# Summing the results on VectorE, putting the last routed block first and halving it, and multiplying whole f32 operands in the second shared product of nine pairs

**Trace summary.** One profiled execution on the slowest core, in us unless ns is written; L12 is line 12 of the kernel. 1 busy time (PEld: TensorE's weight loads), 2 busy tenths in 40 slices (PEclk: granted clock), 3 DMA queues, 4 the chain that ended last, 5 costly groups with the idle time before them and its releaser, 6 DMA issues.

```text
span 447.4 us, 11574 instructions
## 1 busy us (share of the span) xinstructions
PE 417.8 (93%) x3048; PEld 384.1 (86%) x3049; DVE 340.2 (76%) x1015; ACT 253.3 (57%) x596; POOL 256.8 (57%) x294
## 2 busy tenths in 40 slices
PE   4779999999999999699999999999999999997892
PEld 4679999999999988478888888888888888997882
DVE  2577888887788778478777777877778775679993
ACT  2647887777777863534544445454454536456670
POOL 3831455664566667705666666666666668325662
PEclk9989999999999999999999999999999999998997
DMA  7443685566555535522333333333333332599723
GB/s 231 124 143 119 200 262 182 188 194 205 181 185 156 193 127 176 184 72 80 111 116 107 94 94 106 110 113 94 94 105 109 111 101 94 177 389 330 259 99 114
DMA packets 48507, 68.54 MB, mean 153 GB/s; under 512 B 6597, under 2 KB 33487, under 8 KB 48344
## 3 DMA queue, kind: packets, MB, share of 16 engines
q1 hardware_dynamic: 41656, 49.95, 35.9%
q0 software_dynamic: 6528, 17.90, 11.7%
q10 hardware_dynamic: 288, 0.26, 0.2%
HBM read 39.70 MB, written 28.39 MB: 152 GB/s over the span
## 4 chain that ended last, share of the span: by engine, by line
PE 77%; DVE 9%; DMA 4%; issue 3%; SPq 3%; ACT 1%; POOL 1%; DVEq 0%; POOLq 0%; ACTq 0%
PE bank L1274 63%; PE bank L1300 12%; DVE yg L1214 2%; DVE hidl L1050 2%; DMA xg<-normed 2%; DMA xg<-sorted_x 1%; DMA wstage<-in_L_xattn_Wk 1%; DVE hid L1044 1%; DVE xgl L1035 1%; SPq L361 1%; PE bank L1368 1%; SPq L447 1%; SPq L362 1%; DMA routed<-yb,dest_ring 1%; PE bank L1292 0%
## 5 line engine op out<-in xcount | busy, mean ns | idle before, releaser
L613 POOL TENSOR_TENSOR yb<-yb,y_bias 128x256 f32<-128x256 f32 x72 | 52.8, 751 | 57.7 <-ACT yb L636 57.6
L618 POOL DMA_INDIRECT routed<-yb,dest_ring x72 | 70.4, 977 | 17.5 <-issue 11.5
L585 POOL DMA_INDIRECT sorted_x<-xn,slot_ring x64 | 63.2, 988 | 18.6 <-issue 17.2
L836 ACT ACTIVATE hb<-hb 128x256 f32<-128x256 f32 x72 | 29.8, 413 | 77.0 <-DVE hb L1237 77.0
L1274 PE MATMUL bank<-rw1h,xgl 128*128 x144 | 60.6, 421 | 0.2 <-issue 0.2
L1237 DVE TENSOR_TENSOR hb<-bank,h_bias 128x512 f32<-128x512 f32 x72 | 49.4, 690 | 12.5 <-PE bank L1274 11.6
L1274 PE MATMUL bank<-rw1l,xgh 128*128 x144 | 57.4, 398 | 0.0
L1274 PE MATMUL bank<-rw1h,xgh 128*128 x144 | 57.1, 397 | 0.0
L1274 PE MATMUL bank<-rw2h,hidl 128*128 x144 | 43.3, 301 | 0.5 <-issue 0.5
L628 POOL TENSOR_TENSOR yg<-yg 128x512 f32<-128x512 f32 x16 | 26.3, 1655 | 29.4 <-ACT yg L636 25.9
L1225 DVE TENSOR_TENSOR xgl<-bank,xgh 128x512 fp32r<-128x512 f32 x36 | 24.9, 691 | 22.6 <-ACT xgh L636 22.6
(11 more groups left out here) (217 smaller groups left out, 1392.6 us busy)
## 6 DMA issues: line engine op xcount, KB each, us to landing
xg<-sorted_x SPq DMA_DIRECT2D x72, 129.0 KB, 2.1
yg<-routed SPq DMA_DIRECT2D x16, 512.0 KB, 6.7
xr<-in_x SPq DMA_DIRECT2D x16, 256.0 KB, 2.9
cx<-in_ctx SPq DMA_DIRECT2D x16, 256.0 KB, 3.0
wstage<-in_L_ffn_rw SPq DMA_DIRECT2D x16, 256.0 KB, 2.8
normed<-xn2T SPq DMA_DIRECT2D x16, 256.0 KB
xg<-normed SPq DMA_DIRECT2D x16, 256.0 KB, 4.1
out<-yg SPq DMA_DIRECT2D x16, 256.0 KB, 2.3
```

Source lines behind the costliest of these rows:

```text
L585: nc.gpsimd.indirect_dma_start(out=sorted_x, out_offset=bass.IndirectOffsetOnAxis(ap=slot_ring[:, q.mod(2), n:n + 1], axis=0), in_=xn2[:, ...
L613: nc.gpsimd.tensor_tensor(yb[:, j.mod(2), a, :], yb[:, j.mod(2), a, :], row_of(y_bias, experts[a]), ALU.add).then_inc(S["yb_biased"], 1)
L618: nc.gpsimd.indirect_dma_start(out=routed, out_offset=bass.IndirectOffsetOnAxis(ap=dest_ring[:, j.mod(4), a:a + 1], axis=0), in_=yb[:, j.m ...
L836: nc.scalar.activation(hb[:, a, 0:F], hb[:, a, 0:F], ACT.Silu).then_inc(gated[a], 1)
```

**Timings so far.**

| | before |
|---|---|
| median of 3 executions | 449.8 us (447.37 to 450.36) |
| the profiled execution's own time | 449.12 us |
| its span in the profile | 447.4 us |
| TensorE busy | 417.8 us (93%) |
| TensorE weight load busy | 384.1 us (86%) |
| VectorE busy | 340.2 us (76%) |
| GpSimd busy | 256.8 us (57%) |
| ScalarE busy | 253.3 us (57%) |
| mean granted TensorE clock | 0.982 of full speed |

**Reference program.**

```python
x = x + xattn(layernorm(x), ctx_1024, Wq, Wk, Wv, Wp, bp)
h = layernorm(x)
# the shared expert, for every token
hs = h @ sw1[0] + sb1[0]                     # 256 -> 512
a, b = split(hs, 2)
shared = (silu(a) * b) @ sw2[0] + sb2[0]     # 256 -> 256
# the routed experts: of 8, each token uses 2
probs = softmax(h @ gate_w + gate_b)
topk_probs, topk_idx = top_k(probs, 2)
hr = h @ rw1[e] + rb1[e]                     # for the experts e of the token
routed = sum over its two experts of topk_prob * (swiglu(hr) @ rw2[e] + rb2[e])
return x + shared + routed
```

**Modification.**

- GpSimd's sums of the two weighted results go to VectorE, as the last operations of each of its steps. Combining is spread over steps 7 to 15 instead of 8 to 16.
- In the last two steps of phase B no whole shared pair is computed any more; only half of the first product of pair 4 stands ahead of the last block's second product. The shared steps of pairs 4 and 5 come after the last block.
- The last block has one half instead of two: with 8 experts, 64 full halves and at most 7 partly filled ones can occur, so the 72nd half never holds a row.
- For pairs 7 to 15 the second shared product multiplies whole f32 operands (`hid_whole`, `sw2_whole`) once instead of three f32r products, so ScalarE's high part and VectorE's remainder of the hidden values fall away there.
- Pairs 6 to 15 are loaded into buffers of their own (`cx_rest`), and the results of all pairs are requested in a row after the last store to `routed`. The last pair's result is stored in two parts.
- Ahead of phase B, SyncE writes four instead of six of the padding rows (ScalarE the other four), the bias load of GpSimd is requested some steps later, and parts of pair 0's shared product and one remainder of pair 1 are moved within the end of phase A.

```diff
--- before
+++ after
+    NEAR = EARLY + 2
+    WHOLE = 7
...
+            sw2_whole = after_experts.enter_context(nc.sbuf_tensor("sw2_whole", [P, KF, C], f32))
+            hid_whole = after_experts.enter_context(nc.sbuf_tensor("hid_whole", [P, 2, KF, BR], f32))
+            cx_rest = after_experts.enter_context(nc.sbuf_tensor("cx_rest", [P, PAIRS - NEAR, KC * BR], f32))
...
+        def result_of(q, t0, t1=None):
+
+            if q == PAIRS - 1 and t0 == 1:
+                return banks[0][:, 0:C]
+            return C_Y[q % 2][:, t0 * C:(t0 + 1 if t1 is None else t1) * C]
...
-        def c_step(s):
-
-            return s.offset - BLOCKS + EARLY
-
-        combined = {8: (0, 1), 9: (2, 10), 10: (3, 11), 11: (4, 12), 12: (5, 13), 13: (6, 14), 14: (7, 15),
-                    15: (8,), 16: (9,)}
+        def halves_of(j):
+
+            return 1 if j.r is None and j.offset == BLOCKS - 1 else 2
+
+        def rows_of(t, n, k=2):
+
+            return t.rearrange("p (k r) -> p k r", k=k)[:, :, 0:n * P]
+
+        def normed_of(q):
+
+            return cxT[:, q % 2] if q < NEAR else cx_rest[:, q - NEAR]
+
+        combined = {7: (0, 1), 8: (2, 10), 9: (3, 11), 10: (4, 12), 11: (5, 13), 12: (6, 14), 13: (7, 15),
+                    14: (8,), 15: (9,)}
+        group = {q: (sorted(combined).index(s), 16 * len(combined[s])) for s in combined for q in combined[s]}
         y_order = [q for s in sorted(combined) for q in combined[s]]
         assert sorted(y_order) == list(range(PAIRS))
+        y_loaded = by_parity("y_loaded", len(combined))
...
-        SP_PADS = E - 2
+        SP_PADS = E // 2
...
-                    for a in range(2):
+                    for a in range(halves_of(j)):
...
+                if s.r is None and s.offset == 0:
+                    sp.wait_ge(S["w_lo"], E * KC)
+                    sp.wait_ge(S["gate_ps"], PAIRS)
+                    sp.dma_start(y_bias[:], rb2.rearrange("(a e) c -> a e c", a=1).broadcast_to((P, E, C)))\
+                        .then_inc(S["y_bias_loaded"], 16)
 
             for s in (-3, -2):
                 step(At(s))
-            sp.wait_ge(S["w_lo"], E * KC)
-            sp.wait_ge(S["gate_ps"], PAIRS)
-            sp.dma_start(y_bias[:], rb2.rearrange("(a e) c -> a e c", a=1).broadcast_to((P, E, C)))\
-                .then_inc(S["y_bias_loaded"], 16)
             steps_b(sp, step)
 
             for q in (EARLY, EARLY + 1):
                 sp.wait_ge(S["rows_lo"], BLOCKS - 1 + q - EARLY)
                 sp.wait_ge(S["dest_made"], BLOCKS - 1 + q - EARLY)
                 load_normed(q)
-            for q in (EARLY + 2, EARLY + 3, EARLY + 4):
-                sp.wait_ge(S["c_lo"], q - 1)
-                load_normed(q)
+            sp.wait_ge(S["yb_ps"], BLOCKS)
+            sp.dma_start(sw2_whole[:], sw2[0].rearrange("(k p) c -> p k c", p=P)).then_inc(S["whole_loaded"], 16)
+            for q in range(NEAR, PAIRS):
+                sp.dma_start(cx_rest[:, q - NEAR], normed[q]).then_inc(c_rest_loaded[q >= NEAR + 2], 16)
 
             for i in range(2):
-                sp.wait_ge(y_stored[i], 32 * ((BLOCKS + 1 - i) // 2))
+                sp.wait_ge(y_stored[i], 16 * sum(halves_of(At(j)) for j in range(i, BLOCKS, 2)))
...
+                    .then_inc(y_loaded[group[q][0]], 16)
...
-            for q in y_order[:2]:
+            for q in y_order:
                 load_y(q)
-            ahead = 2
-            for s in range(EARLY + 2, PAIRS + 2):
-                if EARLY + 4 < s + 2 < PAIRS:
-                    sp.wait_ge(S["c_lo"], s + 1)
-                    load_normed(s + 2)
-                for q in y_order[ahead:ahead + 2]:
-                    load_y(q)
-                ahead += 2
-                for q in combined.get(s - 1, ()):
+            for s in range(EARLY, PAIRS):
+                for q in combined.get(s, ()):
                     if q < PRE:
                         store_out(q)
-                if s - 2 >= PRE:
-                    store_out(s - 2)
-            sp.wait_ge(S["out_stored"], 16 * PAIRS)
+                if s - 1 >= PRE:
+                    store_out(s - 1)
+            q = PAIRS - 1
+            for t in range(2):
+                sp.wait_ge(S["c_final"], q + 1 - PRE + t)
+                sp.dma_start(out[2 * q + t], yg_of(q, 0)[:, t, :]).then_inc(S["out_stored"], 16)
+            sp.wait_ge(S["out_stored"], 16 * (PAIRS + 1))
...
             steps_b(pool, step)
-
-            for n, q in enumerate(y_order):
-                pool.wait_ge(S["c_weighted"], n + 1)
-                pool.wait_ge(S["c_added"], n + 1)
-                nc.gpsimd.tensor_tensor(yg_of(q, 0), yg_of(q, 0), yg_of(q, 1), ALU.add).then_inc(S["c_out"], 1)
-
...
             def c_high(q):
-                act.wait_ge(c_loaded[q % 2], 16 * (q // 2 + 1))
+                if q < NEAR:
+                    act.wait_ge(c_loaded[q % 2], 16 * (q // 2 + 1))
+                else:
+                    act.wait_ge(c_rest_loaded[q >= NEAR + 2], 16 * (2 if q < NEAR + 2 else PAIRS - NEAR - 2))
...
-                copy(flat(cxh[:, q % 2]), cxT[:, q % 2]).then_inc(S["c_hi"], 1)
+                copy(flat(cxh[:, q % 2]), normed_of(q)).then_inc(S["c_hi"], 1)
...
-                if EARLY <= s + 1 < PAIRS:
+                if EARLY < s < PAIRS - 1:
                     c_high(s + 1)
                 if EARLY <= s < PAIRS:
                     c_gate(s, 0)
                     c_gate(s, 1)
                 if EARLY <= s < PAIRS:
-                    c_hidden_high(s, 0)
-                    c_hidden_high(s, 1)
+                    if s < WHOLE:
+                        c_hidden_high(s, 0)
+                        c_hidden_high(s, 1)
                 for q in combined.get(s, ()):
-                    act.wait_ge(y_loaded[q], 16)
+                    act.wait_ge(y_loaded[group[q][0]], group[q][1])
...
-                if s.r is None and s.offset >= BLOCKS - 1:
-                    shared_step(c_step(s))
+                    n = halves_of(j)
+                    copy(yb[:, j.mod(2), 0:n].rearrange("p a c -> p (a c)"), B_YB[:, 0:n * C]).then_inc(S["yb_sb"], 1)
+                if s.r is None and s.offset in (BLOCKS - 1, BLOCKS):
+                    c_high(EARLY + s.offset - BLOCKS + 1)
...
-            for s in range(EARLY + 2, PAIRS + 2):
+            for s in range(EARLY, PAIRS + 2):
                 shared_step(s)
...
-                    c_low(1)
...
                 if f == 0:
-                    wait(dve, S["c_hid_lo"], q)
+                    wait(dve, S["c_hid_lo"], min(q, WHOLE))
                     if q == EARLY:
                         dve.wait_ge(S["hidT_ps"], BLOCKS)
-                nc.vector.scalar_tensor_tensor(chid[:, f], C_H[q % 2][f][:, 2 * P:4 * P], sb1_s[:, KF + f:KF + f + 1],
+                    if q >= WHOLE:
+                        dve.wait_ge(S["yb_ps"], BLOCKS)
+                        wait(dve, S["c_y_ps"], q - 1)
+                to = chid[:, f] if q < WHOLE else hid_whole[:, q % 2, f]
+                nc.vector.scalar_tensor_tensor(to, C_H[q % 2][f][:, 2 * P:4 * P], sb1_s[:, KF + f:KF + f + 1],
                                                cgate[:, f], ALU.add, ALU.mult).then_inc(c_hid[f], 1)
...
+                c_low(1)
...
@@ -1196,17 +1221,19 @@
                     c_base(s - 2)
                 if PRE <= s - 2:
                     q = s - 2
-                    dve.wait_ge(S["c_y_ps"], q + 1)
                     dve.wait_ge(S["c_out"], y_order.index(q) + 1)
-                    nc.vector.tensor_tensor(yg_of(q, 0), C_Y[q % 2][:].rearrange("p (t c) -> p t c", t=2), yg_of(q, 0),
-                                            ALU.add).then_inc(S["c_final"], 1)
-                if EARLY <= s + 1 < PAIRS:
+                    for t0, t1 in ((0, 2),) if q < PAIRS - 1 else ((0, 1), (1, 2)):
+                        dve.wait_ge(S["c_y_ps"], q + 1 + t0)
+                        y0 = yg_of(q, 0)[:, t0:t1, :]
+                        result = result_of(q, t0, t1).rearrange("p (t c) -> p t c", c=C)
+                        nc.vector.tensor_tensor(y0, result, y0, ALU.add).then_inc(S["c_final"], 1)
+                if EARLY < s < PAIRS - 1:
                     c_low(s + 1)
                 if EARLY <= s < PAIRS:
                     c_hidden(s, 0)
                     c_hidden(s, 1)
                 for q in combined.get(s, ()):
-                    dve.wait_ge(y_loaded[q], 16)
+                    dve.wait_ge(y_loaded[group[q][0]], group[q][1])
                     if q < PRE:
                         dve.wait_ge(S["c_base"], q + 1)
                     for t in range(2):
...
                     last.then_inc(S["c_added"], 1)
-                if EARLY <= s < PAIRS:
...
                     wait(dve, h_ps[1], j.v - 1)
-                    nc.vector.tensor_tensor(flat(xgl[:, j.mod(2)]), B_ROWS[j.mod(2)][:],
-                                            flat(xgh[:, j.mod(2)]), ALU.subtract).then_inc(S["rows_lo"], 1)
-                    for a in range(2):
```

(78 more changed lines are left out.)

16 lines of the change are left out of this document (7 added, 9 removed).

**After the run.** Change in run time: -2.9%.

| | before | after |
|---|---|---|
| median | 449.8 us (447.37 to 450.36) | 435.9 us (434.89 to 436.09) |
| span in the profile | 447.4 us | 434.2 us |
| VectorE busy | 340.2 us | 334.7 us |
| GpSimd busy | 256.8 us | 227.6 us |
| TensorE busy | 417.8 us (93%) | 412.4 us (95%) |

The ratio is 0.9705, 95% interval 0.9666 to 0.9743: 3% faster, 13.9 us by the medians.

The account below looks back on a forecast made before the run. VectorE was taken as the limit from the last routed block on. About 6 us from earlier results, 5 to 6 us from lighter steps and 1 us before the blocks made 12 us: 438 us, between 433 and 444.

Parts of the forecast that it names:

- the earlier results: From the last routed block on: last store lands near 380 us instead of 386.6, combining starts a step earlier; about 6 us.
- the start of the blocks: Before the first block: pads and the late bias load together gain 1 us.
- The lighter steps: VectorE's combining steps: without GpSimd's sums and two hidden remainders, about 0.8 us less each, 5 to 6 us over seven.
- The short durations: VectorE's combining without GpSimd's sums: remainder 0.60 us instead of 0.917, weighted add about 0.44 us instead of 0.593.
- The whole operands on TensorE: TensorE's combining steps: one whole product replaces three split ones per half; unpriced, should stay just under VectorE's period.
- The strongest way to the other side: Short durations do not return, sixteen VectorE sums cost 1 us each, whole-operand products take longer; ends at 452 us.

**Why the prediction was right, and where its sum was not.**

I forecast 438 us and 435.9 us came, inside the range. The direction and the place were right; of the three terms of the sum one was right, one was wrong and one stays open, and a term of 3 us was missing. That the total came so near is partly luck: the earlier results gave some 2 us instead of 6, and 3 us at the end of the program, which the sum left out, and 3 us instead of 1 us at the start of the blocks, whose cause is open, made up for it. The main cause, by the runs: **VectorE's combining step fell from about 5.5 us to 4.77 us, just under TensorE's, because GpSimd no longer works beside it and nine pairs have no hidden remainders, and only both together do this; and the program no longer ends with GpSimd.** From ScalarE's copy of the last block's result to the end of the span the kernel before took 68.1 us and the changed one 60.2 us: 4.9 us less in the shared steps, 3.0 us less behind the last addition. With the sums back on GpSimd and three f32r products in all pairs, and all else as changed, it was 68.6 us again, and the kernel took 446.2 us. So these two measures make 8 of the 13.2 us of span; the other 5.2 us lie ahead of that copy, 3.0 us of them already at the tenth block.

- **The lighter steps (forecast 0.8 us per step, 5 to 6 us in all): right.** Before, six steps that combine took 33.0 us (400.2 to 433.2 us between VectorE's additions of the shared result), 5.5 us each; after, 28.6 us, 4.77 us each. The shared steps as a whole became 4.9 us shorter. The short durations came back as assumed: four weighted adds 1.67 us, the remainder 0.69 us, where beside GpSimd's sums, with otherwise the same kernel, they were 2.69 and 1.44 us. (The row that I took for a remainder alone, 0.60 us at 400.80 us, is a part of one that took 1.18 us beside GpSimd's sum; 0.60 us from one start to the next was right all the same.) Which operations stretched can be read from their operands: those with both tensors in SBUF did, the addition to the residual with one operand in PSUM took 0.68 us either way. The Trainium skill says just this in "SBUF — State Buffer", section "Who interferes with whom": a VectorE instruction with two SBUF inputs contends with a GpSimd instruction that reads SBUF, one with at most one SBUF input, outside its two-port modes, does not. The trace agrees, by these numbers.
- **What the sum left out: TensorE behind VectorE.** With the sums back on GpSimd alone VectorE's step was 5.37 us and the shared steps 2.7 us longer; with the three f32r products alone 5.44 us and 4.4 us; with both the shared steps were 5.5 us longer, less than the two added up. With both put back the step was 5.4 us as well: neither measure alone shortens VectorE's step (what else separates the three losses is not taken apart). TensorE's own step is 4.83 us (408.00 to 412.83 us from one second product to the next), so either measure put back lets VectorE set the pace, and the step falls only with both: TensorE then runs 358 matmuls in 49.99 us without a gap. Behind some of its gaps it ran at the lower of its two clock levels (granted 0.50 from 410 to 412 us with both put back, behind a gap of 2.1 us, and the same in the kernel before from 408 to 410 us, behind one of 2.3 us), behind others not (1.00 with both put back, behind a gap of 2.5 us up to 396.81 us, and 1.00 throughout the combining steps with the three f32r products alone, whose gaps are up to 1.4 us). The unbroken run has neither the gaps nor the lower clock; the forecast did not count that.
- **The whole operands on TensorE (forecast: just under VectorE's step): nearly.** A half of the second product takes TensorE 0.98 us from whole operands (408.00 to 408.98 us with its bias) and 0.82 us from three f32r products. TensorE is now level with VectorE, or 0.06 us above. Whole operands cost TensorE 0.3 us per step; they pay because they take two remainders off VectorE.
- **The earlier results (forecast 6 us): the step that failed.** I had the last store to `routed` land near 380 us and the combining start as much earlier. The last block's product did end 5.5 us earlier, but 3.0 us of that are there at the tenth block; the fewer matmuls of the last blocks are worth some 2 us, not 6. And the loads of the ten later pairs now go out at the same moment, 2.6 MB on the same DMA engines. The scatters to `routed` from 372 to 392 us, before and after (the last figure is the median from issue to landing, us):

```profile
routed<-yb,dest_ring POOLq DMA_INDIRECT x6, 2.4
```

```profile
routed<-yb,dest_ring POOLq DMA_INDIRECT x4, 5.8
```

SyncE, which waits for the last one, requested the first results at 384.9 us, against 386.7 us before: 1.8 us earlier, not 6. VectorE's first weighing began 7.8 us earlier even so (390.11 against 397.95 us), but the end does not hang on it: TensorE's last unbroken run starts at 381.44 us, when the pair loads are there, and the only wait for results behind that is one of 0.5 us on ScalarE. With the never-used half put back the kernel took 438.7 us, 2.8 us more; in the trace 0.9 us of this are the half's, 0.8 us are there before any edited block. With the first shared products of pairs 4 and 5 put ahead of the last block again it took 443.3 us; 3.7 us of that lie between the last block and the last stretch, since nothing then covers the 5 us in which the later pairs are loaded. That loss belongs to the new loads: before, the pairs' buffers were free sooner, and the loads did not wait for the last block. That kernel also shows what the loads do to a scatter: they go out later there, and the two scatters ahead of them landed in 2.4 us each, the one beside them in 6.7 us.
- **The end of the program (not forecast): 3 us.** Before, the span ended 6.55 us after GpSimd's last sum, though the last store had landed some 3 us ahead of that; after, GpSimd has finished at 379 us and the span ends with the last store. By this the late end costs 3 us: 5.4 us from the last addition to the end of the span before, 2.3 us after. With only the last two sums put on GpSimd, with all steps undisturbed, the kernel took 441.2 us, and the span ended 6.45 us behind GpSimd's last instruction.
- **The start of the blocks (forecast 1 us): not settled.** The first steady block starts 2.8 us earlier in the trace after, 3.0 us by the tenth block. The load that shared the DMA with the bias load, 3.35 us before, takes 2.08 us now; but six kernels that differ from the changed one only behind that point are 0.8 to 3.3 us behind it at the tenth block, so the whole gain lies within what kernels with the same start differ by. A lower granted clock goes with the two largest of these differences (0.68 and 0.58 from 188 to 192 us, for 3.3 and 2.5 us), not with all: one is 1.8 us with a granted clock of 1.00 there.

The strongest way to the other side, that sixteen sums on VectorE would cost 1 us each and the short durations would not return, did not happen: a sum takes 0.69 us, 0.60 us from one start to the next.

**What to carry to other kernels.**

Moving an operation from GpSimd to a saturated VectorE can make VectorE faster: here its step fell from 5.37 to 4.77 us where the hidden remainders were gone, and stayed at 5.4 us where they were not. So count what GpSimd's operation stretches beside it, by operands (two in SBUF or one in PSUM), before counting what is added. When two engines are nearly level, compare their whole steps: a measure on one of them pays only until the other sets the pace, and what then counts is that the pacing engine runs without gaps. And when a store is to come earlier, look at which transfers are released by the same event, and whether anything on the longest chain waits for that store at all.

**What the runs showed of the hardware.**

- The span ends 6.44 to 6.55 us after GpSimd's last instruction in four kernels in which GpSimd works to the end; in the changed kernel, whose GpSimd has finished 55 us earlier, it ends within about 0.4 us of the landing of the last store. What GpSimd does in that time no trace shows.
- A 128x256 product of whole f32 operands, in two instructions, took TensorE about 0.43 us ((0.98 us less 0.12 us of bias) / 2), three f32r products of the same size about 0.35 us. Whole operands are not cheap for TensorE here, and not ruinous either.
- An indirect scatter of GpSimd that lands in 2.4 us took 5.4 to 6.7 us beside 2.6 MB of loads in the changed kernel.
- Behind gaps of 2.1 and 2.3 us TensorE's granted clock fell to 0.50, the lower of its two levels; behind one of 2.5 us it stayed at 1.00.
